# Head mixes of an attention as 60-row matmuls on quarter tiles, with scores by way of a DRAM scratch

## The chip, the core and the metric

The kernel runs on one core of one Trainium2 chip. The core has TensorE (PE, matmuls, which write to PSUM banks), VectorE (DVE), ScalarE (ACT), GpSimd (POOL) and SyncE (SP, which issues most DMA transfers). Each engine runs its own list of instructions in order; semaphores join them. The metric is the device time of one execution in microseconds (us).

## What is computed

One block of a vision and text transformer for 64 images, cut from the reference to what matters:

```python
h = tokens(x) + text                                    # [64, 165, 192], 36 patches and a class token, 128 text tokens
qkv = (layernorm(h) @ Wqkv + bqkv)                      # 12 heads of 16
attn = einsum('bhqd,bhkd->bhqk', q * scale, k)
attn = einsum('bhqk,hg->bgqk', attn, Wl) + bl           # first mix of the heads
attn = softmax(attn)
attn = einsum('bhqk,hg->bgqk', attn, Ww) + bw           # second mix of the heads
out  = einsum('bhqk,bhkd->bqhd', attn, v) @ Wproj + bproj
h = h + out
h = h + experts(layernorm(h))                           # shared expert and two of three routed ones
```

An image has S = 165 tokens of D = 192 and 12 heads of 16. Between scores and softmax, and again after it, the 12 heads are mixed by 12 x 12 matrices, so all heads of a query are needed together.

## The kernel before

Three stages follow each other: `embed_patches` (patches and class token to `h0`), `attention` (to `h1` in DRAM) and `experts` (22 chunks of tokens). Only `attention` is changed. It takes the images in a software pipeline, with lists written out by hand: each engine has `step(i, u)` per image, which runs `slot(i, u, j)` for each group j of tiles; in one step different slots work on images i - 2 to i + 3. The steady part is a loop whose body is two images.

A tile is QS = 10 queries with all 12 heads: 120 rows. There are 17 tiles, in groups of three (six slots per image). The first mix is folded into the queries: DVE makes, for each output head g, `qg` = q times a column of the mixing matrix that holds the scale (`wls`, L613 and its rest of 64 rows, L615), 24 instructions per image. Logits of a tile (`logits`, L646 and L647) are then two fp32 matmuls of 120 weight columns against all 165 keys (166 columns), over 128 and 64 of the 192 rows. DVE takes negative maxima (`maxima`, L557), POOL adds the bias (`shifts`, L421 and L423), ACT the exponentials with row totals (`exponentials`, L489), DVE the reciprocals (L564), and POOL multiplies the exponentials by them (`normalised`, L429). The second mix (`mix`, L658) takes exponentials as weights, 83 and 82 keys at a time, against the 121 x 120 matrix `kron`, and so also turns keys onto partitions; ACT and DVE copy one half each out of PSUM into `am` (L500, L584). `values` (L671) multiplies each head's `am` by a 32-column window of v, four heads beside each other on 32 columns of the array each. Query and key products, value and output products run in `product` (L96), each operand split into a high and a low part; the transposes of normalised tokens are L708 and L709. PSUM: two banks for logits, four for mixes, one (`ps_q`) for transposes and products, one (`ps_o`) for values and the output product.

A matmul in fp32 shows as two records (and two weight loads) in the trace, one with split operands (L96) as one.

SP issues per image two loads of tokens, two of residuals and two stores of results (L370 to L389), and once, ahead of its loop, the 28 loads of expert weights (L395, at 183.71 us and after).

The lines that set the order on PE:

```python
n, js, ps = (i, j + 1, pa) if j < GROUPS - 1 else (i + 1, 0, 1 - pa)
if has(n):
    logits(n, ps, js)
...
n, _, jm = ago(i, u, j, 2)
if has(n):
    mix(n, jm)
```

## Time and profile before

| what | value |
|---|---|
| median of 3 runs | 2565.45 us (2559.51 to 2566.49) |
| the profiled execution | 2561.21 us |
| its span, first to last instruction | 2559.4 us |
| mean granted clock of TensorE | 0.986 |
| DMA, mean over the span | 25 GB/s |

The page of the profile lists busy time by engine, the span in 40 slices (each digit a tenth), DMA queues, and groups of instructions with their mean duration and the idle time ahead of them. A timeline gives single instructions with their start; matmuls overlap, so their starts are what tells the pace. A windows view gives each engine's busy time in a stretch and the clock that TensorE was granted (1.00 is 2.4 GHz, 0.50 is 1.2 GHz). The SP rows show when a transfer is issued.

### The profile page before, as it was taken

How to read it: one execution, taken by the hardware profiler on the slowest of the kernel's cores; microseconds unless marked ns; L12 is line 12 of the kernel's file. 1: busy time of each engine (PE TensorE's matmuls, PEld its weight loads, DVE VectorE, ACT ScalarE, POOL GpSimd, SP SyncE). 2: the span in 40 equal slices, each digit the busy share in tenths (PEclk: the TensorE clock that was granted, in tenths of full speed). 3: DMA queues.
4: the chain of work that ended last, by engine and by line, in shares of the span. 5: the costliest groups of instructions: out<-in, count | busy, mean ns of one | idle time of the engine just before them, and what ended most of it. 6: DMA issues, size and time to landing. Idle time of an engine off the chain costs nothing. (4 is left out here: it accounts for less than half of the span.)

```text
span 2559.4 us, 61856 instructions
## 1 busy us (share of the span) xinstructions
PE 2488.2 (97%) x20864; PEld 2355.1 (92%) x20864; DVE 1787.0 (70%) x5534; ACT 1123.2 (44%) x3855; POOL 794.0 (31%) x1760
## 2 busy tenths in 40 slices
PE   8699999999999999999999997899999999999998
PEld 8599999999999999999999997799999999999997
DVE  4577777777777777777777775767676767676763
ACT  3255555555555555555555555333333333333331
POOL 2355445454555455544555453000000000000000
PEclk9799999999999999999999998999999999999998
DMA  5012000000000000000000000101010101011100
GB/s 166 13 40 61 16 18 17 15 16 18 17 14 16 18 18 14 18 16 18 15 16 16 18 17 25 25 21 33 21 32 21 32 21 33 22 31 26 27 21 18
DMA packets 83075, 65.22 MB, mean 25 GB/s; under 512 B 7882, under 2 KB 82586, under 8 KB 82978
## 3 DMA queue, kind: packets, MB, share of 16 engines
q1 hardware_dynamic: 81922, 63.06, 8.9%
q0 software_dynamic: 1056, 1.07, 0.2%
q8 instruction: 36, 0.59, 0.1%
q14 instruction: 61, 0.50, 0.1%
HBM read 46.06 MB, written 18.04 MB: 25 GB/s over the span
## 5 line engine op out<-in xcount | busy, mean ns | idle before, releaser
L489 ACT ACTIVATE at_ex<-at_bank,at_shift 120x165 f32<-120x165 f32 x1088 | 417.6, 392 | 223.2 <-POOL at_shift L423 221.4
L658 PE MATMUL at_bank<-co_kron,at_ex 121*83 121x120 f32 (+1 forms) x4352 | 509.2, 266 | 0.0
L646 PE MATMUL at_bank<-at_kt,at_qg 128*120 128x166 f32 x2176 | 493.6, 308 | 5.0 <-DVE at_qg_r L615 4.9
L647 PE MATMUL at_bank<-at_kt_r,at_qg_r 128*120 128x166 f32 x2176 | 484.8, 304 | 0.0
L658 PEld LDWEIGHTS at_bank<-co_kron,at_ex 121*83 121x83 f32 (+1 forms) x4352 | 476.3, 152 | 0.3 <-issue 0.3
L429 POOL TENSOR_TENSOR at_ex<-at_ex,at_scale 120x495 f32<-120x495 f32 (+1 forms) x384 | 370.8, 966 | 168.7 <-DVE at_scale L564 168.6
L891 ACT ACTIVATE ex_act_g<-ex_bank 128x480 f32<-128x480 f32 x264 | 150.8, 571 | 608.4 <-PE ex_bank L96 608.4
L646 PEld LDWEIGHTS at_bank<-at_kt,at_qg 128*120 128x120 f32 x2176 | 339.4, 183 | 22.3 <-issue 16.6
L1014 DVE TENSOR_TENSOR ex_hid<-ex_act_g,ex_bank 128x480 f32<-128x480 f32 x264 | 171.2, 649 | 262.4 <-ACT ex_act_g L891 262.2
L647 PEld LDWEIGHTS at_bank<-at_kt_r,at_qg_r 128*120 128x120 f32 x2176 | 353.0, 183 | 0.0
L557 DVE TENSOR_REDUCE at_neg_max<-at_bank 120x3 f32<-120x495 f32 (+1 forms) x384 | 240.7, 627 | 139.7 <-PE at_bank L647 139.4
L500 ACT ACTIVATE at_am<-at_bank 83x360 f32<-83x360 f32 (+1 forms) x384 | 174.5, 454 | 302.5 <-PE at_bank L658 298.8
L584 DVE COPY at_am<-at_bank 82x360 f32<-82x360 f32 (+1 forms) x384 | 192.2, 500 | 161.5 <-PE at_bank L658 153.7
L613 DVE TENSOR_SCALAR at_qg<-at_q,at_wls 128x170 f32<-128x170 f32 x768 | 288.6, 376 | 8.6 <-ACT at_q_r L524 4.6
L1084 PE MATMUL ex_bank<-ex_down_h,ex_hid_hi 128*120 128x192 f32 x1056 | 286.4, 271 | 7.8 <-DVE ex_y L1001 7.8
L615 DVE TENSOR_SCALAR at_qg_r<-at_q_r,at_wls_r 64x170 f32<-64x170 f32 x768 | 286.1, 372 | 0.0
L1086 PE MATMUL ex_bank<-ex_down_l,ex_hid_hi 128*120 128x192 f32 x1056 | 285.9, 271 | 0.0
L1085 PE MATMUL ex_bank<-ex_down_h,ex_hid_lo 128*120 128x192 f32 x1056 | 285.1, 270 | 0.0
L855 POOL TENSOR_TENSOR ex_var_eps<-ex_moments,ex_eps 120x4 f32<-120x4 f32 x22 | 4.4, 201 | 833.8 <-DVE ex_moments L931 833.8
L421 POOL TENSOR_TENSOR at_lifted<-at_neg_max,co_bl 120x3 f32<-120x3 f32 (+1 forms) x384 | 74.2, 193 | 551.4 <-DVE at_neg_max L557 551.3
L489 ACT ACTIVATION_READ_ACCUMULATOR at_ex<-at_bank,at_shift 120x1 f32 x1088 | 216.9, 199 | 0.0
L1084 PEld LDWEIGHTS ex_bank<-ex_down_h,ex_hid_hi 128*120 128x120 f32 x1056 | 198.0, 188 | 10.4 <-issue 8.4
(199 smaller groups left out, 5305.0 us busy)
## 6 DMA issues: line engine op xcount, KB each, us to landing
ex_h<-h_scratch SPq DMA_DIRECT2D x22, 360.0 KB, 3.8
ex_hres<-h_scratch SPq DMA_DIRECT2D x22, 360.0 KB, 3.8
out<-ex_y SPq DMA_DIRECT2D x88, 90.0 KB, 1.7
em_x<-in_xT SPq DMA_DIRECT2D x32, 216.0 KB, 2.6
at_tok<-in_txt SPq DMA_DIRECT2D x64, 96.0 KB
at_res<-in_txt SPq DMA_DIRECT2D x64, 96.0 KB
h_scratch<-at_hout SPq DMA_DIRECT2D x64, 96.0 KB
at_tok<-h_scratch SPq DMA_DIRECT2D x64, 27.8 KB
```

The costliest lines, as they stand in the source:

```text
L429: pool.tensor_tensor(ex[0:HQ, e, 0:nt, :], ex[0:HQ, e, 0:nt, :], scale[:, b, 0:nt].rearrange("p (t a) -> p t a", a=1).to_broadcast([HQ, nt ...
L489: last = act.activation(ex[0:HQ, j % EX, k, :], ps_s[b][0:HQ, k * SE:k * SE + S], ACT.Exp, bias=shift[:, b, k:k + 1], accum_out=total[:, b ...
L557: dve.tensor_reduce(out=neg_max[:, b, 0:nt], in_=ps_s[b][0:HQ, 0:nt * SE].rearrange("p (t k) -> p t k", k=SE)[:, :, 0:S], op=ALU.max, axis ...
L584: dve.tensor_copy(mixed(am[0:S - KB, pn, 1, :], ja), mix_bank(ps_m[1][ja % 2], ja, 0, S - KB)).then_inc(s_a1, 1)
L613: dve.tensor_scalar(head(qg[:, 1 - pa, :], g), tiles(q[:]), wls[:, g:g + 1], None, ALU.mult).then_inc(s_qg, 1)
L615: dve.tensor_scalar(head(qg_r[0:DR, 1 - pa, :], g), tiles(q_r[:]), wls_r[:, g:g + 1], None, ALU.mult).then_inc(s_qg, 1)
L646: pe.matmul(out, qg[:, pa, t * HQ:(t + 1) * HQ], kt[:, pa, :], start=True, stop=False)
L647: last = pe.matmul(out, qg_r[:, pa, t * HQ:(t + 1) * HQ], kt_r[:, pa, :], start=False, stop=True)
L658: last = pe.matmul(bank_[b][0:keys.stop - keys.start, n * HQ:(n + 1) * HQ], ex[0:HQ + 1, j % EX, n, keys], kron[:], start=True, stop=True)
L1084: pe.matmul(o, hid_hi[:, u, fi, cols], down_h[:, fi, :], start=(fi == 3 * k), stop=False)
L1085: pe.matmul(o, hid_lo[:, u, fi, cols], down_h[:, fi, :], start=False, stop=False)
L1086: last = pe.matmul(o, hid_hi[:, u, fi, cols], down_l[:, fi, :], start=False, stop=(fi == 3 * k + 2))
```

## The change

Plain scores q k are made once per image on PE (`scores`, three blocks of 55 queries, 32 rows of two heads per matmul: `q_even` and `q_odd` hold zeros for the other head), copied out of a pair of PSUM banks by ACT and DVE (`scores_out`), written to a DRAM scratch by SP (`put_scores`) and read back (`get_scores`) so that a partition holds one of 5 queries and one of 12 heads: 60 rows, even units of 5 queries in rows 0 to 59 and odd ones in rows 64 to 123. Logits are the matmul of this with a 60-column matrix `kron_l` that holds the mixing matrix and the scale, one for each half of the rows, each onto its own half of the columns. Exponentials and maxima run on all 128 partitions. The second mix takes 55 keys at a time and crosses to the other half of the columns, so that on PE the logits of one group and the mix of a group three slots earlier, issued tile by tile in turn (`logits_and_mix`), lie on the four quarters. The reciprocals are multiplied into a copy of the mixing matrix (`scaled_mix`, POOL, 120 columns per group) instead of the exponentials. v lies in both halves of the rows, in four versions, with SP copying the halves over (`other_halves`). Values are 72 matmuls of 85 columns.

Groups are of two tiles (nine slots per image, the last with one tile), logits have a ring of three banks, mixes two banks which either ACT (groups 4, 5, 6 and 8) or DVE (the others) copies out whole. The output product moves to `ps_q`. The steady loop's body is four images. Tokens are loaded four images ahead.

```diff
-GROUP = 3
+GROUP = 2
...
-EX = 3
+EX = 4
...
+HS = QS // 2
+HU = H * HS
+KB = S // 3
+KP = 64
+QB = S // 3
+TH = TILES * HS
+HEADS = (0, 1, 8, 2, 3, 10, 4, 5, 9, 6, 7, 11)
 
...
+            def put_scores(n, p, b):
+
+                wait(sp, s_lg[b], 32 * (n - 1))
+                sp.sem_inc(s_go_dma, 1)
+                sp.wait_ge(s_sc0, 3 * n + b + 1)
+                sp.wait_ge(s_sc1, 3 * n + b + 1)
+                for r in range(4):
+                    sp.dma_start(scores_dram[p, QB * b:QB * (b + 1), 3 * r:3 * r + 3, :].rearrange("q h k -> q (h k)"),
+                                 sc[64 * (r % 2):64 * (r % 2) + QB, b, r // 2, :]).then_inc(s_put[b], 16)
...
+            def get_scores(n, p, b):
+
+                sp.wait_ge(s_put[b], 64 * (n + 1))
+                sp.sem_inc(s_go_dma, 1)
+                wait(sp, s_s, GROUPS * (n - 1) + (1, 3, 6)[b])
+                units = scores_dram[p].rearrange("(u s) h k -> u (s h) k", s=HS)
+                first, end = QB // HS * b, QB // HS * (b + 1)
+                for r in range(2):
+                    lo = first + (first + r) % 2
+                    hi = end - (end - 1 + r) % 2
+                    sp.dma_start(lg[64 * r:64 * r + HU, p, lo // 2:(hi - 1) // 2 + 1, :],
+                                 units[lo:hi:2].rearrange("u x k -> x u k")).then_inc(s_lg[b], 16)
...
+            def other_halves(n, u):
+
+                sp.wait_ge(s_v, 2 * (n + 1))
+                sp.sem_inc(s_go_dma, 1)
+                wait(sp, s_vd, 48 * n)
+                lower, upper = slice(0, KP), slice(KP, 2 * KP)
+                for to, slot_to, src, slot_src in ((lower, 1, upper, 0), (upper, 1, lower, 0), (upper, 2, lower, 2)):
...
             def step(i, u):
+                p = (u + 1) % 2
+                if has(i + 1):
+                    other_halves(i + 1, (u + 1) % 4)
                 if has(i - 1):
                     wait(sp, s_resb, 2 * (i - 1))
...
+                if has(i + 1):
+                    get_scores(i + 1, p, 0)
+                    put_scores(i + 1, p, 1)
+                if has(i - 2):
+                    out_image(i - 2)
+                if has(i + 1):
+                    put_scores(i + 1, p, 2)
+                    get_scores(i + 1, p, 1)
+                    get_scores(i + 1, p, 2)
+                if has(i + 4):
+                    wait(sp, s_xc, 2 * (i + 4))
+                    load_tokens(i + 4)
+                if has(i + 2):
+                    put_scores(i + 2, 1 - p, 0)
 
...
+            def scaled_mix(n, un, jp):
+
+                e, nt = (un + jp) % EX, len(group_tiles(jp))
                 pool.wait_ge(s_scale, GROUPS * n + jp + 1)
-                pool.tensor_tensor(ex[0:HQ, e, 0:nt, :], ex[0:HQ, e, 0:nt, :], scale[:, b, 0:nt].rearrange(
-                    "p (t a) -> p t a", a=1).to_broadcast([HQ, nt, S]), ALU.mult).then_inc(s_norm, 1)
+                pool.tensor_tensor(kron_s[:, e, 0:nt, :],
+                                   kron_w[:].rearrange("p (a c) -> p a c", a=1).to_broadcast([128, nt, HU]),
...
+            def scores_out(n, b):
+
+                act.wait_ge(s_sc, 3 * n + b + 1)
+                wait(act, s_put[b], 64 * n)
+                act.activation(sc[0:KP + QB, b, 0, :], ps_o[0:KP + QB, 0, 0:3 * S], ACT.Copy).then_inc(s_sc0, 1)
...
+            def queries(n):
+
+                dve.wait_ge(s_q, 2 * (n + 1))
+                rest = blocks(ps_q[0:DR, 6 * (KB + 1):9 * (KB + 1)], KB + 1, KB)
+                for odd in range(2):
+                    dve.tensor_scalar(blocks(q_rest[odd * DR:(odd + 1) * DR, :], KB, KB), rest, bqr[:],
+                                      even[0:DR, odd:odd + 1], ALU.add, ALU.mult).then_inc(s_qr, 1)
...
+            def scores(n, b):
+
+                if b == 0:
+                    pe.wait_ge(s_k, 3 * (n + 1))
+                    pe.wait_ge(s_q, 2 * (n + 1))
+                    pe.wait_ge(s_qr, 2 * (n + 1))
+                    wait(pe, s_olo, 2 * (n - 2))
+                else:
+                    pe.wait_ge(s_sc0, 3 * n + b)
+                    pe.wait_ge(s_sc1, 3 * n + b)
+                for m, (q, k) in enumerate(((q_even, k_main), (q_odd, k_main), (q_rest, k_rest))):
+                    for r in range(4):
+                        rows = slice(32 * r, 32 * r + 32)
+                        last = pe.matmul(ps_o[64 * (r % 2):64 * (r % 2) + QB, r // 2, m * S:(m + 1) * S],
+                                         q[rows, QB * b:QB * (b + 1)], k[rows, :], start=True, stop=True)
+                last.then_inc(s_sc, 1)
...
+            def logits_and_mix(n, p, j, im, um, jm):
+
+                nl, nm = 0, 0
+                if has(n):
+                    nl = len(group_tiles(j))
+                    if j in (0, 2, 5):
+                        pe.wait_ge(s_lg[(0, 2, 5).index(j)], 32 * (n + 1))
+                    wait(pe, s_exp, GROUPS * n + j - 2)
+                if has(im):
+                    nm = len(group_tiles(jm))
+                    e, b = (um + jm) % EX, (um + jm) % 2
+                    pe.wait_ge(s_norm, GROUPS * im + jm + 1)
+                    before = ago(im, um, jm, 1)
+                    if has(before[0]):
+                        by_act, by_dve = moved(before[0], before[2])
+                        wait(pe, s_ma, by_act)
+                        wait(pe, s_md, by_dve)
+                pe.sem_inc(s_go, 1)
+                for k in range(max(nl, nm)):
+                    if k < nl:
+                        for r in range(2):
+                            last = pe.matmul(ps_s[j % 3][64 * r:64 * r + 64, k * S:(k + 1) * S], kron_l[64 * r:64 * r + HU, :],
+                                             lg[64 * r:64 * r + HU, p, j * GROUP + k, :], start=True, stop=True)
+                        if k == nl - 1:
+                            last.then_inc(s_s, 1)
+                    if k < nm:
+                        width = GROUP * HS
+                        out = ps_m[b][:, 0:3 * H * width].rearrange("p (a g c) -> p a g c", a=3, c=width)
+                        for blk in range(3):
+                            for r in range(2):
+                                to = KP * (1 - r)
+                                last = pe.matmul(out[to:to + KB, blk, :, k * HS:(k + 1) * HS],
+                                                 ex[64 * r:64 * r + HU + 1, e, k, KB * blk:KB * (blk + 1)],
+                                                 kron_s[64 * r:64 * r + HU + 1, e, k, :], start=True, stop=True)
+                        if k == nm - 1:
+                            last.then_inc(s_m, 1)
+
...
+            def values(p, u):
+
+                for pairs, at in ((range(0, 4), 0), (range(4, 6), TH)):
...
+                                for r in range(2):
+                                    half = 1 - r
+                                    rows = slice(KP * half, KP * half + KB)
+                                    slot_ = 2 if blk == 2 else (blk + half) % 2
+                                    last = pe.matmul(ps_o[to:to + VW, r, at:at + TH], vz[rows, u, slot_, w],
+                                                     am[rows, p, blk * H + g, :], start=(odd + blk == 0),
+                                                     stop=(odd == 1 and blk == 2))
                 return last
```

The extra steps of PE by slot: scores of a block in slots 0, 2 and 7, transposes 1, query and key product 3, values 4, value product 6, output product 8. Of the other engines: copies of x in slot 2 (ACT, DVE), keys in 4 and queries in 5 (ACT) and 6 (DVE), results of values in 5 and 6, v in 7, the sum with the residual in 0 (DVE).

## Rows read from the trace of the kernel before

**Rows 1.** The page: busy us (share) xinstructions, and granted clock in 40 slices

```profile
PE 2488.2 (97%) x20864; PEld 2355.1 (92%) x20864; DVE 1787.0 (70%) x5534; ACT 1123.2 (44%) x3855; POOL 794.0 (31%) x1760
...
PEclk9799999999999999999999998999999999999998
```

**Rows 2.** Stretches: us, busy us by engine (instructions), granted clock, DMA share, GB/s

```profile
70.00:90.00 20.00, 6.47 (x29) 5.53 (x29) 11.32 (x31) 2.14 (x8) 9.86 (x22) 0.50 0.05 15
...
900.00:992.50 92.50, 92.50 (x894) 89.78 (x893) 68.28 (x217) 49.22 (x200) 46.49 (x105) 1.00 0.06 16
```

**Rows 3.** Timeline of SP's issues: start us, us, queue, line, transfer, count

```profile
900.48 0.35 SPq L370 DMA_DIRECT2D at_tok<-in_txt  x1
...
901.02 0.27 SPq L371 DMA_DIRECT2D at_tok<-h_scratch  x1
...
923.61 0.35 SPq L370 DMA_DIRECT2D at_tok<-in_txt  x1
```

**Rows 4.** Timeline of PE's matmuls within one image (same columns)

```profile
901.33 0.27 PE L708 MATMUL at_bank<-co_ident,at_xhat 128*128 128x128 f32 x1
...
901.77 0.45 PE L646 MATMUL at_bank<-at_kt,at_qg 128*120 128x166 f32 x2
...
902.33 0.45 PE L646 MATMUL at_bank<-at_kt,at_qg 128*120 128x166 f32 x2
...
904.22 2.46 PE L671 MATMUL at_bank<-at_am,at_vz 83*32 83x166 f32 x48
...
906.61 0.54 PE L646 MATMUL at_bank<-at_kt,at_qg 128*120 128x166 f32 x2
...
906.99 0.45 PE L647 MATMUL at_bank<-at_kt_r,at_qg_r 128*120 128x166 f32 x2
...
908.28 0.35 PE L96 MATMUL at_bank<-at_x_hi,at_wqk_hi 128*128 128x166 f32 x1
...
910.04 1.40 PE L658 MATMUL at_bank<-co_kron,at_ex 121*83 121x120 f32 x12
...
911.27 0.45 PE L646 MATMUL at_bank<-at_kt,at_qg 128*120 128x166 f32 x2
...
916.63 0.33 PE L96 MATMUL at_bank<-at_wv_hi,at_x_hi 128*83 128x192 f32 x1
...
917.59 0.46 PE L646 MATMUL at_bank<-at_kt,at_qg 128*120 128x166 f32 x2
```

**Rows 5.** The page's groups of DVE, ACT and POOL: busy us, mean ns

```profile
L429 POOL TENSOR_TENSOR at_ex<-at_ex,at_scale 120x495 f32<-120x495 f32 (+1 forms) x384 | 370.8, 966 | 168.7 <-DVE at_scale L564 168.6
...
L557 DVE TENSOR_REDUCE at_neg_max<-at_bank 120x3 f32<-120x495 f32 (+1 forms) x384 | 240.7, 627 | 139.7 <-PE at_bank L647 139.4
...
L500 ACT ACTIVATE at_am<-at_bank 83x360 f32<-83x360 f32 (+1 forms) x384 | 174.5, 454 | 302.5 <-PE at_bank L658 298.8
...
L584 DVE COPY at_am<-at_bank 82x360 f32<-82x360 f32 (+1 forms) x384 | 192.2, 500 | 161.5 <-PE at_bank L658 153.7
...
L613 DVE TENSOR_SCALAR at_qg<-at_q,at_wls 128x170 f32<-128x170 f32 x768 | 288.6, 376 | 8.6 <-ACT at_q_r L524 4.6
...
L615 DVE TENSOR_SCALAR at_qg_r<-at_q_r,at_wls_r 64x170 f32<-64x170 f32 x768 | 286.1, 372 | 0.0
```

**Rows 6.** Timeline of SP's issues: first and last of 28 expert weights

```profile
183.71 1.54 SPq L395 DMA_DIRECT2D experts_raw<-in_sg  x3
...
200.27 0.59 SPq L395 DMA_DIRECT2D experts_raw<-in_rd  x1
```

**Rows 7.** The page: DMA queue, and two kinds of issues with landing times

```profile
q1 hardware_dynamic: 81922, 63.06, 8.9%
...
out<-ex_y SPq DMA_DIRECT2D x88, 90.0 KB, 1.7
...
em_x<-in_xT SPq DMA_DIRECT2D x32, 216.0 KB, 2.6
```

More of the change, by code:

```diff
@@ L506, in slot @@
[L506 to L512 removed]
+                    act.activation(mixed_to(un % 2, ja), mixed(ps_m[(un + ja) % 2], ja), ACT.Copy).then_inc(s_ma, 1)
@@ new lines, in slot @@
+                if j == 5 and has(i - 1):
+                    act.wait_ge(s_av, i)
+                    wait(act, s_pr, i - 1)
+                    act.activation(by_query(o[0][:]), halves(ps_o, slice(0, TH)), ACT.Copy).then_inc(s_ohi, 1)
+                    act.activation(by_query(o[2][0:DR, :]), halves(ps_o, slice(TH, 2 * TH))[0:DR], ACT.Copy
+                                   ).then_inc(s_ohi, 1)
+                if j == 5 and has(i + 2):
+                    main = blocks(ps_q[:, 0:3 * (KB + 1)], KB + 1, KB)
+                    for odd, dst in enumerate((q_even, q_odd)):
+                        act.activation(blocks(dst[:], KB, KB), main, ACT.Identity, bias=bq_half[:, odd:odd + 1],
+                                       scale=even[:, odd:odd + 1]).then_inc(s_q, 1)
@@ L662, in values @@
-            def values(pa):
-                for heads, at in ((range(0, 8), 0), (range(8, H), SE)):
+            def scores(n, b):
[13 more added lines that the diff above has]
+                last.then_inc(s_sc, 1)
@@ L1130, in layout @@
     bqkv = g["L0_attn_bqkv"]
-    rows = np.arange(HQ)
+    row = np.arange(128) % 64
+    used = row < HU
+    step_l, head_l = np.where(used, row // H, 0), np.array(HEADS)[row % H]
+    head_w, step_w = np.where(used, row // HS, 0), row % HS
+    bias_row = row == HU
+    wl, ww, bw = g["L0_attn_Wl"], g["L0_attn_Ww"], g["L0_attn_bw"]
+    one = np.arange(HS)[None]
+    f32 = np.float32
     return {
```

477 lines of the change are left out of this document (229 added, 248 removed).

## The prediction

> **What bounds the kernel now.** I read the page's busy shares first: TensorE (PE) is busy 97% of the span, VectorE (DVE) 70%, ScalarE (ACT) 44%, and the granted clock is at its upper level nearly throughout [rows 1]. A busy share of PE is not yet proof, as the ends of matmuls are modelled, so I go on to one steady stretch. In 92.5 us of the attention loop PE is busy for all 92.50 us at clock 1.00, while DVE has 68.28, ACT 49.22 and POOL 46.49 [rows 2]. The same load of tokens is issued at 900.48 and 923.61 [rows 3], so an image takes 23.13 us, the stretch is four images, and 64 images are 1480 us of the 2559.4 us span. The rest, embedding before and experts after, is not touched.
>
> The starts of matmuls tell where an image's 23.13 us go; I take differences of starts, never durations, which overlap [rows 4]. A tile of logits (two fp32 matmuls, four records) takes 902.33 - 901.77 = 0.56; 17 tiles 9.5. Twelve mix records take 911.27 - 910.04 = 1.23, or 0.103 each; 68 of them 7.0. Values 906.61 - 904.22 = 2.4, query and key product 910.04 - 908.28 = 1.76, value product 917.59 - 916.63 = 0.96, the output product is like that one (1.0), transposes 901.77 - 901.33 = 0.44. The sum is 23.1: PE has no slack in the loop, and whatever is taken off it counts until another engine is as late.
>
> **What the change does to PE.** Logits no longer contract 192 rows per tile of 120 outputs. Plain scores are made once per image, go through DRAM into a layout of 60 rows (5 queries by 12 heads), and the head mix is a 60-row matmul, as is the second mix. Two 60-row blocks sit in rows 0 to 63 and 64 to 127, and each meets its own half of the columns, so two logits matmuls and two mixes can lie on four quarters of the array at once.
>
> The price of one quarter comes from today's records. A record of 166 columns takes 0.14 (four in 0.56), one of 120 columns 0.103, so one of 60 columns is estimated at 0.052. Logits of a tile are two records on each of two quarters: 0.28. Its mix is three matmuls, six records, on each of the two others: 0.31. Whether quarters run abreast is the heart of it. Today's value matmuls stand on 32 columns each, four or two abreast: 48 records in 2.4 us are 0.05 each [rows 4], against 0.14 for the same 166 columns on the whole array, so column tiles do overlap. Row tiles occur nowhere in the trace of before. Bounds: 0.31 per tile if all four quarters overlap, 0.56 + 2 x 0.31 = 1.18 if none do. I take 0.31, the row of the column tiles being the nearest: 17 x 0.31 = 5.3 us.
>
> Scores are 36 matmuls of 165 columns on 32 rows, four abreast: nine rounds of 0.28 are 2.5 (5.0 if two abreast, 10.1 if none). Values become 72 matmuls of 85 columns, eight abreast for pairs 0 to 3 and four for the last two: 12 rounds of two records at 0.072 are 1.7 (3.4 if row halves don't overlap). The kept products and transposes stay 4.2. Going into another tile shape and back costs something: the first logits after the values needed 906.99 - 906.61 = 0.38 where 0.28 is normal, so 0.1 each way; eight steps of an image leave the quarter shape, 16 x 0.1 = 1.6. Nine slots with a wait at their head, 0.1 each by the same row, are 0.9. Sum for PE: 5.3 + 2.5 + 1.7 + 4.2 + 1.6 + 0.9 = **16.2 us**.
>
> **The other engines.** ACT has 49.22 / 4 = 12.3 us of work per image [rows 2]. Six evacuations of 0.45 and two copies of v (0.7 together, an estimate by the evacuations' length per column) go; four evacuations at 0.47, three score copies of 495 columns (estimated 0.6 each from the 360 columns of 0.45) and one more key copy (0.4) come [rows 5]: about 13. DVE has 68.28 / 4 = 17.1. The 24 head-wise multiplications of 0.375 go (9.0), six evacuations of 0.5 become five; maxima become nine of two tiles instead of six of three (about even), three score copies of 0.65 and two query copies of 0.37 come [rows 5]: about 11.5. POOL has 11.6; it loses the normalisation of the exponentials, six of 0.97, and gets nine products of 120 columns, at 1.9 ns per column by the same row about 0.3 each, so it falls below 9. All three lie beside PE, as cover they have 3 us or more. Folding the scale into the mixing matrix moves work from 495 columns to 120, and lies on POOL alone.
>
> **SP and the DMAs.** The order queue is the new load. An image now issues 27 transfers instead of 6: 12 score writes, 6 score reads, 3 copies of v between row halves, and the 6 of before. The trace has two prices for an issue: 901.02 - 900.48 = 0.54 with computed addresses [rows 3], and 28 constant ones between 183.71 and 200.90 (the last starts at 200.27 and takes 0.59), 0.61 each [rows 6]. By these SP needs 21 x 0.61 + 6 x 0.54 = 16.1 us; a single one takes 0.27 to 0.59, so 10 to 17 bounds it. The read of the third block waits for the landing of its write, 1.7 to 2.6 us after issue [rows 7], of which two reads of the second block cover about 1.2: 1 more. What waits behind it on SP: loads of tokens four images ahead, results, the next image's writes. The logits that need the reads start most of an image later, so latency is covered as long as SP turns round within an image. Bytes are no bound: today's packets took 8.9% of 16 engines for 63.06 MB, that is 58 us per MB of engine time, 3.6 us over 16 engines; 2.6 MB of scores per image come to 9.5 us [rows 7].
>
> **Waits that are new.** One PSUM bank now carries, in turn, transposes, three products, and the results that ACT and DVE copy out, and one pair of banks carries scores and values. PE waits in slot 6 for the queries that DVE makes in the same slot (0.8 us behind maximum, evacuation and reciprocal by [rows 5]), and in slot 3 for x_lo. The loop's body is four images long instead of two, which can add a stall for code. No row prices these; below zero is excluded, as none removes work. Bounds 0 and 3 us, taken 1.5, by two waits of about 0.8. PE's image becomes 16.2 + 1.5 = **17.7 us**, a little over SP's 17.1.
>
> **The sum.** 64 x (23.13 - 17.7) = 347 us less. Once, SP issues 28 transfers of expert weights in 17.2 us [rows 6], now in front of score transfers with little slack: 0 to 17, taken 10. The profiled execution took 2561.2, 1.8 over its span: 2561.2 - 347 + 10 = 2224; the median of the runs shown is 4 above that execution, so I predict **2228 us**.
>
> **Rivals.** *SP sets the pace*: 17.1 us of issue and landing, and three waits on the way (slots 3, 7 and 8) that it can't make up; at 19.5 us per image the time is 2561 - 232 + 10 + 4 = 2343. For it: 0.61 for back-to-back issues. Against: single issues of 0.27. *All hidden*: PE waits nowhere and SP issues at 0.35 to 0.5; 15.5 us per image, 2561 - 488 + 14 = 2087.
>
> *Row halves that share a bank take turns* (the one on the other side). Both logits matmuls of a tile write one bank, both mixes another, and two of four score matmuls one. If matmuls from different row halves into one bank can't overlap, a tile costs 0.62, + 5.3, and scores 5.0, + 2.5: 17.7 + 7.8 = 25.5 us, 2561 + 152 + 14 = 2727, slower. It decides as soon as more than 5.4 us of overlap is lost. For it: no row shows row tiles. Against: in the trace column tiles share one bank and overlap. That is Gotcha 1 of the Trainium skill's page TensorEngine Tiling (Array Packing), section Restrictions and Gotchas, which says that different row tiles can't access the same PSUM bank at once; the trace of before can't show it.
>
> *Mix outputs in runs of five columns at double price*: the new mix writes 5 of every 10 columns, where today's writes 120 together; at 0.103 per record a tile is 0.62, 23.0 us per image, 2561 - 8 + 14 = 2567, no change. For it: nothing in the trace has such an output on PE. Against: a record is paced by its columns in every row. The Trainium skill's page PSUM — Partial Sum Buffer, section Specifications, says that any non-contiguous access pattern slows matmuls significantly, without a figure.
>
> *The clock falls*: where PE idled between stages, 6.47 us busy of 20, the granted clock was 0.50 [rows 2], its 1.2 GHz level. If waits in the loop did the same, the 13.7 us of streaming double: about 31.4 us, 2561 + 531 + 14 = 3106. Against: in the loop PE would still be busy nine tenths.
>
> **Chances.** Forecast 0.52, SP 0.21, all hidden 0.08, runs of five 0.06, shared bank 0.08, clock 0.05. The first three lie between 2087 and 2343; with 0.8 us more per image on SP's case and a little below the hidden one the range is 2080 to 2420, which leaves out the last three, 0.19. A measurement of this kernel tells some 0.3% from no change. Faster: 0.81 and half of the runs of five, 0.84; within 0.02; slower 0.14.
>
> **What would show it.** Right: four starts of quarter-tile matmuls within a few hundredths, a tile of logits and mix in about 0.31 us; an image about 17.7 us apart in SP's loads; clock 1.00 in the loop; DVE near 11.5 and ACT near 13 us per image; PE's waits short and on ACT or DVE. Wrong: row halves that start one after the other, mix records at 0.1, SP issuing without pause with PE waiting for landings, or a clock of 0.5 in the loop.

## The result, and the profile after

The changed kernel takes 2534.59 us (median; 2528.04 to 2547.96) beside 2564.52 us for the kernel before on the same chip: ratio 0.9886, 95% interval 0.9845 to 0.9928. It is faster by 1.1%, where 13% were forecast; the forecast of 2228 us and its upper end of 2420 us are both missed. The profiled execution is the slowest of the four, 2547.96 us, its span 2545.7. Ratios here and below are to the kernel before on the same chip; its median there was 2561.5 to 2564.5 us, so differences in us between kernels that ran on different chips are good to some 3 us.

Page of the kernel after: busy us (share) x instructions, the granted clock in 40 slices, two DMA queues (packets, MB, share of 16 engines).

```profile
PE 2244.3 (88%) x40320; PEld 1964.8 (77%) x40320; DVE 1547.2 (61%) x4643; ACT 1179.4 (46%) x3855; POOL 711.9 (28%) x1753
...
PEclk9788898888898988889888898999999999999999
...
q1 hardware_dynamic: 280450, 250.06, 37.5%
q8 instruction: 316, 5.18, 0.9%
```

PE's instructions have nearly doubled against [rows 1], 97% busy has become 88%, and the clock, at its upper level in the loop before, is now eights and nines there. The queue that carries the engines' own code, q8, moved 5.18 MB.

Windows of the kernel after: us, busy us of PE, PEld (weight loads), DVE, ACT, POOL with instruction counts, granted clock, DMA share, GB/s.

```profile
500.00:1300.00 800.00, 678.01 (x18449) 574.36 (x18449) 467.04 (x1403) 462.24 (x1756) 362.38 (x911) 0.88 0.56 147
...
866.00:874.00 8.00, 6.55 (x251) 5.67 (x239) 5.32 (x19) 4.98 (x23) 4.51 (x12) 1.00 0.50 114
...
906.00:914.00 8.00, 4.58 (x231) 4.00 (x222) 2.42 (x9) 3.98 (x16) 1.13 (x3) 0.91 0.63 174
914.00:922.00 8.00, 7.09 (x110) 6.14 (x114) 4.67 (x15) 3.37 (x14) 6.20 (x15) 0.66 0.31 74
```

The 92.50 of 92.50 us of [rows 2] are gone: PE is idle for 15% of the 800 us, and the clock is 0.88. No other engine is near its limit (DVE 58%, ACT 58%). The third row holds a long pause of PE; in the fourth, behind it, PE is busy again but at clock 0.66, and does half the matmuls of the other two (110 against 231 and 251; it also holds two products of wide matmuls).

Where does PE pause? Its waits in the same 800 us (line, waited for: us in total, times, longest):

```profile
PEld at_bank L765 <- issue: 71.9, 193, 3.6
PEld at_bank L775 <- issue: 46.7, 25, 2.8
PEld at_pair L794 <- issue: 28.0, 15, 3.3
PEld at_bank L100 <- DVE at_q_rest L650: 24.6, 23, 1.8
PEld at_pair L740 <- issue: 22.0, 43, 2.2
```

Only the fourth names another engine: the copies of the queries, ahead of the value product. "issue" is time in which PE waited for nothing that the profile shows. Most of the first row's 193 are small and stand at the heads of slots; those of 1.5 us and more are something else. Weight loads around four of them:

```profile
849.49 0.11 PEld L100 LDWEIGHTS at_bank<-at_wo_rest_lo,at_o_rest 128*37 128x37 f32 x1
852.41 0.17 PEld L765 LDWEIGHTS at_bank<-at_lg,at_kron_l 60*64 60x64 f32 x2 [2.81 <-issue]
...
853.41 0.28 PEld L740 LDWEIGHTS at_pair<-at_k_main,at_q_odd 32*55 32x55 f32 x6
855.65 0.16 PEld L740 LDWEIGHTS at_pair<-at_k_main,at_q_odd 32*55 32x55 f32 x1 [1.96 <-issue]
...
911.06 0.54 PEld L794 LDWEIGHTS at_pair<-at_am,at_vz 55*32 55x32 f32 x25 [3.26 <-issue]
...
914.91 0.29 PEld L100 LDWEIGHTS at_bank<-at_wv_hi,at_x_hi 128*128 128x128 f32 x1 [1.46 <-DVE at_q_rest L650]
```

PE stops in the middle of a run of like matmuls, at 855.65 between two quarters of one score block and at 911.06 inside the values, where there is no wait in the code. The pause at 852.41 is the branch back to the loop's head. In the transfer records each of these ends shortly after a q8 page of 16 KB has landed (a page here is a block of code, not of the profile): over 500 to 1300 us there are 53 such pauses of 0.8 us or more, and the median one ends 1.45 us after the landing of a page and 2.61 us after its start. **So PE looks to be waiting for its own instructions; the experiments test it.** A pass of four images has 4431 PE instructions, for which 19 pages are fetched anew in every pass. How often code is fetched is told by the same queue in 500 to 1400 us of this kernel:

```profile
q8 instruction: 186, 3.05, 1.5%
```

The kernel before has one queue alone in that stretch and no q8: its loop of 940 instructions stays on the engine.

```profile
q1 hardware_dynamic: 21294, 14.83, 5.7%
```

PE seems not to be the only engine that lacks code. In the kernel after, a second instruction queue, q14, is at work, which the kernel before doesn't use there either, and ACT pauses once in a pass (first row: 500 to 1400 us; second: ACT's wait in 700 to 1400 us):

```profile
q14 instruction: 48, 0.39, 0.2%
ACT at_am L563 <- issue: 16.8, 7, 3.1
```

In 500 to 1300 us each of ACT's eight pauses lies behind its own branch, takes 1.9 to 2.8 us and ends 1.1 to 1.6 us after the landing of a q14 page of 8 KB. PE waits for ACT's copies behind it, here together with its own branch. ACT keeps its loop in every run below. Where PE has no branch at that point, it waits for these copies (at_am) 7.2 us in 800, 7 times (body of 28), or 14.5 us, 11 times (no loop on PE); what ACT's loop costs in all is not tested.

### The profile page after: what moved, and what is told of

The parts are those of the page before. It is cut to its first block and busy times, and to the rows that moved or that the text cites. A ratio compares the mean times of both kernels' runs of the same rounds, so it can differ in the third digit from the quotient of the medians.

```text
span 2545.7 us, 105746 instructions
## 1 busy us (share of the span) xinstructions
PE 2244.3 (88%) x40320; PEld 1964.8 (77%) x40320; DVE 1547.2 (61%) x4643; ACT 1179.4 (46%) x3855; POOL 711.9 (28%) x1753
## 3 DMA queue, kind: packets, MB, share of 16 engines
q8 instruction: 316, 5.18, 0.9%
## 5 line engine op out<-in xcount | busy, mean ns | idle before, releaser
L775 PE MATMUL at_bank<-at_kron_s,at_ex 61*55 61x60 f32 x13056 | 521.6, 232 | 73.6 <-issue 72.8
L549 ACT ACTIVATE at_ex<-at_bank,at_shift 128x165 f32<-128x165 f32 x1088 | 421.3, 395 | 225.6 <-POOL at_shift L482 216.0
L765 PE MATMUL at_bank<-at_lg,at_kron_l 60*64 60x165 f32 x4352 | 473.1, 340 | 54.8 <-ACT at_ex L549 23.2
L775 PEld LDWEIGHTS at_bank<-at_kron_s,at_ex 61*55 61x55 f32 x13056 | 443.4, 140 | 82.0 <-issue 81.8
L630 DVE TENSOR_REDUCE at_neg_max<-at_bank 128x2 f32<-128x330 f32 (+1 forms) x576 | 276.9, 481 | 285.1 <-PE at_bank L765 276.1
L482 POOL TENSOR_SCALAR at_shift<-at_neg_max,co_bl 128x2 f32<-128x2 f32 (+1 forms) x576 | 215.6, 374 | 719.0 <-DVE at_neg_max L630 718.0
L765 PEld LDWEIGHTS at_bank<-at_lg,at_kron_l 60*64 60x64 f32 x4352 | 280.8, 145 | 160.2 <-issue 141.3
L489 POOL TENSOR_TENSOR at_kron_s<-at_kron_w,at_scale 128x120 f32<-128x120 f32 (+1 forms) x576 | 215.6, 374 | 75.6 <-DVE at_scale L637 71.9
L549 ACT ACTIVATION_READ_ACCUMULATOR at_ex<-at_bank,at_shift 128x1 f32 x1088 | 218.3, 201 | 0.0
L1217 PEld LDWEIGHTS ex_bank<-ex_down_h,ex_hid_hi 128*120 128x120 f32 x1056 | 196.6, 186 | 10.2 <-issue 8.2
L1219 PEld LDWEIGHTS ex_bank<-ex_down_l,ex_hid_hi 128*120 128x120 f32 x1056 | 196.8, 186 | 0.0
```

Of the source, the lines that this page charges most:

```text
L482: pool.tensor_scalar(shift[:, e, 0:nt], neg_max[:, e, 0:nt], bl[:], bl[:], ALU.subtract, ALU.add).then_inc(s_shift, 1)
L489: pool.tensor_tensor(kron_s[:, e, 0:nt, :], kron_w[:].rearrange("p (a c) -> p a c", a=1).to_broadcast([128, nt, HU]), scale[:, e, 0:nt].re ...
L549: last = act.activation(ex[:, e, k, :], ps_s[j % 3][:, k * S:(k + 1) * S], ACT.Exp, bias=shift[:, e, k:k + 1], accum_out=total[:, e, k:k + 1])
L630: dve.tensor_reduce(out=neg_max[:, e, 0:nt], in_=ps_s[j % 3][:, 0:nt * S].rearrange("p (t k) -> p t k", k=S), op=ALU.max, axis=AX_X, negat ...
L765: last = pe.matmul(ps_s[j % 3][64 * r:64 * r + 64, k * S:(k + 1) * S], kron_l[64 * r:64 * r + HU, :], lg[64 * r:64 * r + HU, p, j * GROUP ...
L775: last = pe.matmul(out[to:to + KB, blk, :, k * HS:(k + 1) * HS], ex[64 * r:64 * r + HU + 1, e, k, KB * blk:KB * (blk + 1)], kron_s[64 * r: ...
```

## The experiments

**Theories.** A: PE outruns the arrival of its code, most of all at the branch back of a body that no longer stays on the engine, and the clock falls behind such pauses. B: pages come late because the scores' transfers are in their way. C: the quarter tiles let the clock fall whatever the code does. D: waits between the engines set the image. Two of the edits leave work out, as their expectations say.

### Two parts of A and one of B

**A longer body** (TensorE only):

```diff
-            with eng.Fori(1, (B - 4) // 4) as it:
-                for u in range(4):
-                    step(4 * it + u, u)
+            with pe.Fori(0, (B - 8) // 28) as it:
+                for u in range(28):
+                    step(28 * it + 4 + u, u % 4)
```

> Changes only the loop of TensorE: a body of 28 images run twice in place of a body of 4 run fourteen times; the instructions executed are the same. Theory A (TensorE outruns the arrival of its own code pages: a page lands about every 4.8 us, two of the roughly six stalls of a pass stand at the loop-back, with the clock at half speed for some us after each): twelve of fourteen loop-backs go, each worth about 4 to 7 us (two stalls of 2 to 3 us and the slow stretch behind them), so 2450 to 2490 us; the stalls in mid-body stay and the longest intervals between images fall from 28 us to about 22. Rival B (pages held up by the transfers of the scores): the same stalls, 2520 to 2550. Rival C (the activity of the quarter tiles lets the clock fall, whatever the code): clock still 0.88 in the loop, 2520 to 2550. Rival D (waits for PSUM or SP): no change, 2535.

Measured: 2453.25 us, ratio 0.9582 (0.9566 to 0.9598). With twelve branches fewer and not one executed matmul changed, 81.3 us are gone, 6.8 per branch. D alone can't do that. The clock rose to 0.93, which C did not expect, and B expected no change:

```profile
500.00:1300.00 800.00, 694.08 (x19826) 592.11 (x19832) 502.38 (x1509) 492.38 (x1883) 390.97 (x982) 0.93 0.60 159
```

**Fewer instructions for the same columns**:

```diff
-                        for blk in range(3):
-                            for r in range(2):
...
-                                last = pe.matmul(out[to:to + KB, blk, :, k * HS:(k + 1) * HS],
-                                                 ex[64 * r:64 * r + HU + 1, e, k, KB * blk:KB * (blk + 1)],
-                                                 kron_s[64 * r:64 * r + HU + 1, e, k, :], start=True, stop=True)
+                        for r in range(2):
...
+                            last = pe.matmul(out[to:to + KB, :, :, k * HS:(k + 1) * HS],
+                                             ex[64 * r:64 * r + HU + 1, e, k, 0:KB],
+                                             kron_s[64 * r:64 * r + HU + 1, e, k, :].rearrange("p (a c) -> p a c", a=1
+                                                                                        ).to_broadcast([HU + 1, 3, HU]),
+                                             start=True, stop=True)
```

> Leaves out two of the three key blocks of the mix: one matmul of 180 columns for each row half and tile in place of three of 60, so that the columns streamed, the bytes, the waits and the tiles stay, and the instructions of TensorE fall from about 1108 to 836 an image. Theory A: a page of 256 instructions then lasts 5.9 us of an image of 19.5 in place of 4.4, stalls fall to those of the loop-back, clock near 0.95, image 19.5 to 20.5 us, 2330 to 2400 us. Rival B: stalls shorten by the number of pages, a quarter fewer, 2440 to 2500. Rival C (clock falls from the quarter tiles): the clock stays at 0.88, 2480 to 2535. Rival D: 2535.

Measured: 2468.35 us, ratio 0.9637 (0.9621 to 0.9653). Faster, but 68 us short of A's range. Image intervals by the stores of the trace go 25 to 30, 20 to 22, 18 to 20 and 18.4 us in each pass (26 to 31, 19 to 24, 20 to 24 and 18 to 21 before the edit): three images of four lost much of their stalls, while the one with the branch stayed nearly as long as it was. PE's wait for the queries grew from 24.6 to 63.0 us in 800 us. So the code theory holds inside the body, and D has a share that I had put too low.

**Fewer bytes**:

```diff
+FEW = 16
...
-                    sp.dma_start(scores_dram[p, QB * b:QB * (b + 1), 3 * r:3 * r + 3, :].rearrange("q h k -> q (h k)"),
+                    sp.dma_start(scores_dram[p, QB * b:QB * (b + 1), 3 * r:3 * r + 3, 0:FEW],
...
-                    sp.dma_start(lg[64 * r:64 * r + HU, p, lo // 2:(hi - 1) // 2 + 1, :],
-                                 units[lo:hi:2].rearrange("u x k -> x u k")).then_inc(s_lg[b], 16)
+                    sp.dma_start(lg[64 * r:64 * r + HU, p, lo // 2:(hi - 1) // 2 + 1, 0:FEW],
+                                 units[lo:hi:2, :, 0:FEW].rearrange("u x k -> x u k")).then_inc(s_lg[b], 16)
```

> Leaves most of the scores out: the writes to the scratch and the reads back move 16 of 165 columns, with the same number of transfers, waits and instructions. Theory A: code stalls stay, only waits for the scores shorten, 2490 to 2535 us, clock still about 0.88 to 0.9. Rival B (the traffic of the scores delays the code pages): pages land at once, stalls go, 2250 to 2350 us, clock near 1. Rival C: 2520 to 2535. Rival D as a wait for the landing of the scores: the image falls to the next limit, below 2450, with the clock unchanged.

Measured: 2477.99 us, ratio 0.9689 (0.9666 to 0.9713).

```profile
500.00:1300.00 800.00, 686.47 (x19683) 582.16 (x19681) 494.61 (x1487) 483.21 (x1857) 386.15 (x966) 0.93 0.27 48
```

With the DMA share at 0.27 in place of 0.56 the time falls by 57 us, more than A and far less than B expected. A pause still ends 2.54 us after its page's start (2.61 before), and pauses per image fall from 3.07 to 2.39 us. The traffic makes the code a little later and has a share, but is not why it is late.

### How long a body stays, and what a branch costs at a slow pace

**The kernel before with bodies of 8 and of 4 images** in place of 2 (the diff shows 8; the other has 4 in its place):

```diff
-            with eng.Fori(2, (B - 4) // 2) as it:
-                for u in range(2):
-                    step(2 * it + u, u)
+            with pe.Fori(0, (B - 8) // 8) as it:
+                for u in range(8):
+                    step(8 * it + 4 + u, u % 2)
```

> The kernel before with a TensorE loop body of 8 images (some 3760 instructions) run seven times in place of 2 images (940, never fetched again in its loop); the instructions executed are the same. Theory A: the body no longer stays and pages are fetched throughout, but TensorE takes 23.1 us for 470 instructions, 12.6 us a page, far slower than a page arrives, so only the seven loop-backs stall, 2 to 5 us each: 2575 to 2600 us, +0.4 to +1.4 percent. If fetching in itself cost nothing at the loop-back either: 2560 to 2566. If pages stalled TensorE whatever its pace: 15 pages a pass at 2 to 3 us, above 2750.

> The kernel before with a TensorE body of 4 images, some 1880 instructions in place of 940, run fourteen times: tells how long a body stays on the engine. Theory A: if it is fetched anew in every pass (trace: instruction pages all through the loop), fourteen loop-backs at the 2.1 us that the body of eight showed, 2588 to 2594 us; if it stays, no page is fetched within the loop and the time is that of before, 2558 to 2566.

Measured: 2576.29 us with eight (ratio 1.0063, 1.0046 to 1.0080) and 2593.11 us with four (1.0116, 1.0093 to 1.0138). The code queue in 500 to 1400 us, first of the body of eight, then of four:

```profile
q8 instruction: 77, 1.26, 0.6%
```

```profile
q8 instruction: 85, 1.39, 0.7%
```

Both are fetched throughout, also the body of four with its 1870 instructions (by the trace). Seven branches cost 14.8 us (2.1 each) and fourteen 30.9 us (2.2 each), and all other images keep their 23.1 us, at clock 1.00 (eight) and with 0.1 us of half clock per image (four). At one page in 11.7 us (77 in 900) PE never catches up with the code; at the changed kernel's pace the same event costs 6.8.

That a taken branch to code that isn't at hand must wait for a fetch is stated by the Trainium skill, Runtime: NRT & Kernel Launch, section Instruction fetch mechanics, and these runs agree: behind each branch of the body of eight PE pauses 1.7 to 1.8 us, to the end 1.6 to 1.7 us after a page has landed. The same section of the Trainium skill calls the crossing from one page to the next mostly hidden; the stalls in mid-body say otherwise here, and the measurement decides. The Trainium skill gives PE room for 2048 instructions in that section, but names no loop that stays: here one of 940 did and one of 1870 did not.

### Both parts of A at once, with and without work left out

**The body of 28 with fewer instructions for the same result**, about 1028 an image by the trace in place of 1108:

```diff
-                    if k < nl:
-                        for r in range(2):
-                            last = pe.matmul(ps_s[j % 3][64 * r:64 * r + 64, k * S:(k + 1) * S], kron_l[64 * r:64 * r + HU, :],
-                                             lg[64 * r:64 * r + HU, p, j * GROUP + k, :], start=True, stop=True)
+                if nl:
+                    for r in range(2):
+                        last = pe.matmul(ps_s[j % 3][64 * r:64 * r + 64, 0:nl * S], kron_l[64 * r:64 * r + HU, :],
+                                         lg[64 * r:64 * r + HU, p, j * GROUP:j * GROUP + nl, :], start=True, stop=True)
...
+                        halves_used = 1 if jm * GROUP + k == TILES - 1 else 2
...
-                            for r in range(2):
+                            for r in range(halves_used):
...
-                    pe.wait_ge(s_k, 3 * (n + 1))
-                    pe.wait_ge(s_q, 2 * (n + 1))
...
-                        wait(pe, s_ma, by_act)
-                        wait(pe, s_md, by_dve)
+                        if (before[2] - 1) % GROUPS not in on_act:
+                            wait(pe, s_md, by_dve)
+                        else:
+                            wait(pe, s_ma, by_act)
```

> The body of 28 images with fewer instructions for the same result: one logits matmul of 330 columns for each row half in place of two of 165, no mix matmul for the padding half of the last tile, ten waits of TensorE fewer where another wait already covers them; about 1017 instructions an image in place of 1108. Theory A (TensorE outruns its code pages): the 1.8 us of stalls in an image of 21.2 fall by the 8 percent fewer pages and by more in the dense stretches, image 20.2 to 20.9 us, 2390 to 2435 us. Rival C (the clock falls from the quarter tiles, whatever the code) and rival D (waits for the other engines, now the next limit): 2440 to 2455, as with the body alone.

Measured: 2407.24 us, ratio 0.9402 (0.9371 to 0.9432), in A's range.

**The mix of 180 columns with the body of 28** (the two edits above together):

> Both at once: the mix with one matmul of 180 columns in place of three of 60 (two of three key blocks left out, about 836 instructions an image) and the body of 28 images. Theory A: in the run with the mix alone three of four images took 18.4 to 20 us and the one with the loop-back 28 to 30; without loop-backs all take 18.4 to 20, so 2320 to 2370 us, clock 0.95 or more. Rival C: the quarter tiles, unchanged, keep the clock at 0.92 or below and the time above 2400. Rival D: the wait for the chain of the projections bank, 1 to 2 us an image when the code is on time, sets 18.4 us as the floor; it is the floor of theory A too.

Measured: 2408.68 us, ratio 0.9406 (0.9387 to 0.9425): 39 us above A's range. Pauses for code are down to 1.03 us an image, as in the lean kernel, but now the first wait with a name in 800 us is

```profile
PEld at_bank L100 <- DVE at_q_rest L650: 65.6, 39, 2.1
```

1.7 us in every image. My note on D in that expectation took this wait for part of the floor of 18.4 us; it did not vanish into the floor: images took 20.5 us, 2.81 of them at the lower clock. The time alone would fit C (above 2400); the clock, 0.93 in the 800 us, is just over the 0.92 that C allowed.

### The queries first

On ACT the copies of the queries stood behind those of the values, on DVE behind a maximum, an evacuation and a reciprocal. The edit moves them ahead:

```diff
+                if j == 5 and has(i + 2):
+                    main = blocks(ps_q[:, 0:3 * (KB + 1)], KB + 1, KB)
...
                 if j == 5 and has(i - 1):
                     act.wait_ge(s_av, i)
...
-                if j == 5 and has(i + 2):
-                    main = blocks(ps_q[:, 0:3 * (KB + 1)], KB + 1, KB)
...
+                if j == 6 and has(i + 2):
+                    queries(i + 2)
                 if has(i):
                     maxima(i, u, j)
...
-                if j == 6 and has(i + 2):
-                    queries(i + 2)
```

In the lean kernel:

> The lean body of 28 images, with the copies of the queries out of the projections bank moved ahead on two engines: on ScalarE before the copies of the values, on VectorE before the maxima of their slot. TensorE waited 53 us in 700 us for them there (1.5 us an image, 33 times), the longest wait left beside the code. If that wait is now on the path: 0.8 to 1.4 us an image, 2330 to 2365 us, with the clock up to 0.98. If code stalls merely take its place (the code arrives at its own rate, and the wait gave it time to): 2385 to 2410. Rival C (the clock falls from the quarter tiles): clock stays at 0.96 or falls as the pace rises.

Measured: 2348.15 us, ratio 0.9165 (0.9141 to 0.9189). In the changed kernel with nothing else:

> The changed kernel with nothing but the queries copied ahead; the body of four images and its 1108 instructions an image stay. Theory A: TensorE lacks code at most of these moments anyway (wait for the queries 21 us in 700 us there, 0.7 us an image), so 2505 to 2530 us, less than half of what the move brings to the lean body. Rival D (waits between the engines set the image): as much as there, 50 us or more, 2485 or below.

Measured: 2494.38 us, ratio 0.9740 (0.9723 to 0.9756). With the mix of 180 columns and the body of 28:

> The mix with one matmul of 180 columns (two of three key blocks left out, 836 instructions an image), the body of 28 images, and the queries copied ahead. The floor of the change with code out of the way: if the clock dips of the run without the move (2.9 us of half clock an image) come from the waits for the queries ahead of them, they go, with the clock at 0.98 or more and 17.5 to 18.5 us an image, 2270 to 2320 us. Rival C: dips stay in images without any pause of 1 us or more, clock 0.93, above 2370.

Measured: 2322.21 us, ratio 0.9068 (0.9043 to 0.9093). That is 2 us above the expected range, with images of 19.0 us in place of 17.5 to 18.5 and a clock of 0.97: the dips shrank from 2.81 to 1.22 us an image, but did not go. C's bounds (0.93, above 2370) are missed by far.

The move is worth 59 us in the lean kernel and 40 in the changed one, between what A and D had said there: the wait is a cause of its own, of which the changed kernel, short of code, shows two thirds. In the lean kernel it went from 62.1 us in 800 us to nothing, and only issues are left:

```profile
PEld at_bank L764 <- issue: 60.8, 204, 4.2
PEld at_pair L794 <- issue: 49.6, 31, 3.1
PEld at_pair L738 <- issue: 16.2, 46, 1.0
```

Code pauses took part of its place (from 1.03 to 1.62 us an image). C falls with these runs: in the lean kernel the quarter tiles are all there and the clock is 0.97. Windows of the lean kernel with the queries first: the 800 us, and two single images.

```profile
500.00:1300.00 800.00, 723.40 (x20035) 620.75 (x20029) 541.76 (x1640) 532.67 (x2050) 421.75 (x1065) 0.97 0.66 173
1320.45:1338.05 17.60, 17.44 (x494) 14.76 (x493) 12.43 (x38) 13.21 (x52) 8.86 (x24) 1.00 0.71 184
1338.05:1356.15 18.10, 14.72 (x440) 13.01 (x444) 9.48 (x29) 9.88 (x43) 7.56 (x21) 0.81 0.70 182
```

In the first image PE is busy nearly throughout, at the upper clock; in the second it paused 3.2 us in the values and the clock is 0.81. All 13 stretches at the lower level in these 800 us begin at the end of a pause of at least 1.8 us or shortly after; in the kernel with 180 columns 11 of 12 do, and the twelfth begins within one. But 4 of the 17 pauses of that length in the lean kernel have no lower clock in the 3 us behind them, so what the clock follows is not settled.

**No loop at all** on PE in this stage, otherwise the same:

> The lean kernel with the queries copied ahead, TensorE with no loop at all in this stage (the body of 28 images run twice becomes straight code): one loop-back and the entry into the loop less than the body of 28, so 5 to 15 us less than that run by theory A; the same within 3 us if the two loop-backs left cost nothing.

Measured: 2346.12 us (2335.07 to 2353.18), ratio 0.9142 (0.9112 to 0.9172): 2 us less than with the two passes of 28, inside the spread of both. The 5 to 15 us did not come; it is the expectation's other case, so the price of the last branches is not shown. Pauses for code are left without any branch of PE, 1.45 us an image, most of them in these two rows (PE's waits in 500 to 1300 us):

```profile
PEld at_bank L775 <- issue: 27.9, 19, 2.9
PEld at_pair L794 <- issue: 24.4, 17, 2.7
```

### What an image is made of

For 500 to 1300 us of each run: the mean image from the stores, PE's pauses of 0.8 us or more with no wait in the code, time at the lower clock, and PE's wait for the queries, all in us per image. What a microsecond of the lower clock costs is read from one slot of logits and mix of the kernel after, 918.42 - 917.03 = 1.39 us at 1.2 GHz against 0.78 us at 2.4 (below): 0.56 us of work is done in it, so 0.44 is lost. The last column is the image less the three: pauses, 0.44 times the lower clock, and the wait.

```
kernel                          us      image  code   lower clock  queries  rest
after                           2534.6  22.91  3.07   5.38         0.70     16.8
queries first only              2494.4  22.15  3.35   4.09         0        17.0
fewer bytes                     2478.0  21.52  2.39   3.12         0.96     16.8
mix of 180 columns              2468.4  21.64  1.97   3.51         1.70     16.4
body of 28                      2453.3  21.28  1.76   3.09         1.06     17.1
180 columns, body of 28         2408.7  20.55  1.03   2.81         1.69     16.6
lean, body of 28                2407.2  20.29  1.03   1.30         1.58     17.1
lean, 28, queries first         2348.2  19.52  1.62   1.08         0        17.4
lean, no loop, queries first    2346.1  19.54  1.45   1.25         0        17.5
180 columns, 28, queries first  2322.2  19.03  1.24   1.22         0        17.3
```

Ten kernels whose images lie between 19.0 and 22.9 us leave 16.4 to 17.5 us. It is a sum, not a proof of each part. It counts up to 0.5 us twice, as PE stood idle in some of the lower clock (1.2 of the 5.38 us in the first row); waits at the heads of slots, those for ACT among them, are in the last column. A count from the other side: starts of one image of the kernel after, at the upper clock and without its pauses, add up to 16.6 us (nine slots 6.8, scores 3.0, values 2.1, products 4.2, transposes 0.6; slot 6, which a pause broke, taken like the others), beside 16.8 in the first row. So there is little room for a further cause of more than about 1 us an image.

## Why the prediction was wrong, point by point

**The streaming was right.** Matmul starts of the kernel after, a slot of two tiles, then the scores:

```profile
921.85 0.36 PE L765 MATMUL at_bank<-at_lg,at_kron_l 60*64 60x165 f32 x2
921.87 0.37 PE L775 MATMUL at_bank<-at_kron_s,at_ex 61*55 61x60 f32 x6
922.04 0.31 PE L765 MATMUL at_bank<-at_lg,at_kron_l 60*64 60x165 f32 x2
922.07 0.33 PE L775 MATMUL at_bank<-at_kron_s,at_ex 61*55 61x60 f32 x6
...
922.63 0.50 PE L740 MATMUL at_pair<-at_k_main,at_q_even 32*55 32x165 f32 x8
...
923.63 0.36 PE L765 MATMUL at_bank<-at_lg,at_kron_l 60*64 60x165 f32 x2
```

Logits and mix start 0.02 us apart, on four quarters of the array, and a slot of two tiles takes 922.63 - 921.85 = 0.78 us against 2 x 0.31 and 0.1 to 0.2 for wait and shape: the four quarters do run abreast. Both rivals on this are refuted, against what the prediction cites for them from the Trainium skill (TensorEngine Tiling (Array Packing), section Restrictions and Gotchas, and PSUM — Partial Sum Buffer, section Specifications): row halves that share a bank overlap, here each onto its own half of the partitions, and runs of five columns keep the price of their 60 columns (six records of [rows 4]'s kind would have needed 0.62 a tile). A score block takes 923.63 - 922.63 = 1.00, three are 3.0 (2.5 and its shape switches expected). The same at the lower clock, from which the 1.39 us above come:

```profile
917.03 0.54 PE L765 MATMUL at_bank<-at_lg,at_kron_l 60*64 60x165 f32 x2
...
918.42 0.81 PE L740 MATMUL at_pair<-at_k_main,at_q_even 32*55 32x165 f32 x8
```

The 16.2 us for PE answer to the 16.6 counted above, 17.7 with waits to the 17.60 us of the lean kernel's image shown above, which found its code on time.

**Of the other engines** ACT was right: 462.24 us in 800, 34.9 images, is 13.2 us an image (13 said). DVE and POOL were set too low, DVE at 13.4 (11.5 said, while the terms listed there add up to 10.3), POOL at 10.4 (below 9 said: shift and scaled mix take 0.37 each, which I had at less). Neither is near the image's length. **SP was right**: between 922.59 and 942.92 us, one image, its issues take at most 15.4 us with their own small waits (16.1 said), and the rival that it sets the pace falls: 118.2 us of 800 it waits for the token buffer, four images ahead of use, and no row of PE's waits names a transfer. Two rows of issues, then SP's waits:

```profile
922.59 1.77 SPq L421 DMA_DIRECT2D at_vz<-at_vz  x3
...
927.53 1.47 SPq L398 DMA_DIRECT2D scores_scratch<-at_sc  x4
```

```profile
SPq L388 <- POOL at_centred L520: 118.2, 34, 6.0
SPq L404 <- DMA scores_scratch<-at_sc: 68.6, 52, 2.2
```

**The one-off had the right size by another path**: behind the 28 expert weights PE waited once for 11.0 us; the 10 said was a choice within 0 to 17.

```profile
PE at_bank L765 <- POOL at_kron_s L489: 11.0, 1, 11.0
```

No score transfer was named there. POOL stood 13.0 us, to 228.59, for the residual of the image, which SP issued behind the weights at 223.98, and shift and scaled mix stood behind it.

**The step that failed is the term "new waits", 1.5 us an image with bounds 0 and 3.** It held three things: the projections bank's chain, "two waits of about 0.8", and a "stall for code" without a price of its own. The chain measured 0.7 us in the changed kernel and up to 1.7 when the code was on time; that was well placed. The code measured 3.07 us in pauses, and the image has 5.38 us at the lower clock, 1.9 to 2.4 lost by them; some of that belongs to the wait for the queries, as 4.09 are left with these first. Together some 6 us in place of 1.5; the difference to the forecast's image is 22.91 - 17.7 = 5.2, and over the 56 images of the loop that is 291 of the 320 us that the profiled execution lies above 2228. The experiments take 127 us of it away by branches and instructions (the lean body) and another 59 by the wait, 186 of the 306 us to the median; the rest is known from the table's sum alone. The bound of 3 us was the real fault: it came from waits between engines, and nothing in it was worked out from the number of instructions. No row of the kernel before could price a stall for code, but the number itself was at hand. The changed image has 528 records of matmuls on PE (18449 in 34.9 images), each with its weight load, where the image before had 224 [rows 2]; its loop body of 4431 instructions is nearly five times as long as the 940 that stayed.

**The clock rival had the right mechanism and the wrong condition.** It said that waits in the loop might bring the clock of [rows 2]'s 0.50 and spoke against it by PE being busy nine tenths. PE was busy 85% and the clock 0.88: single pauses of some 2 us were enough, which a mean busy share doesn't show. It was rated as all or nothing, at 3106 us, so its mild form lay in no case and in no range.

**The sign** came out as forecast, by 30 us instead of 333, and with little to spare: an image takes 22.91 us in the loop of the profiled execution where it took 23.13.

## What to carry to other kernels

Cutting work into smaller matmuls multiplies the instructions, so count instructions per microsecond and the length of the loop's body along with the columns: here a loop of 940 instructions stayed on TensorE and one of 1870 did not, each branch back then cost 2.1 us at 20 instructions a microsecond and 6.8 us at 48 (the slow clock behind it included), and dense stretches lacked code in mid-body too. Look at the other engines' loops as well: ACT's lost 1.9 to 2.8 us behind each of its branches. Long bodies, one wide matmul in place of two, and dropped waits brought 127 us (2534.6 to 2407.2) with the columns as they were but for a padding half; moving two copies ahead in their queues brought 59 more, to 2348.15 us, 8.4% below the kernel before. Price a pause of TensorE with the slow clock that follows it, not alone.

## What the runs showed of the hardware

- A q8 page of 16 KB took 1.0 to 1.25 us to move (medians of the kernels), and PE went on about 1.4 us after it had landed in the kernels with the change, 1.5 to 1.7 us in the kernel before with bodies of 4 and 8; 233 PE instructions came with one on average (4431 in 19). Halving the DMA share (0.56 to 0.27) changed the 2.61 us from start to resumption only to 2.54.
- Matmuls on both row halves and both column halves, two row halves writing one bank on different halves of its partitions, started within 0.02 us of each other and finished a slot in 0.78 us.
- In the kernel after, PE's granted clock went to its 1.2 GHz level for 3.4 to 10.2 us at a time at or after pauses of 1.3 to 3.6 us, with PE busy on both sides of them; a slot took 1.39 us there in place of 0.78.
